# An image tower with a sort inside: weight preparation moved under the sort, the last norm's affine part folded into the output weights, filler matmuls in the attention, and gates without a GpSimd power

## What was changed

It is several edits at once.

- **Last norm.** Its gain and shift leave GpSimd. `normalise` on ScalarE writes straight into `normed` and raises `res_ready`. `w_out` is multiplied by the gain (a column of `norm_cols`), and shift @ `w_out` is added to `out_b`.
- **Weight preparation.** The 14 loads and all products for the biases move from the start of attention into the tokenizer: loads behind the keys' on SyncE's queue, scaling right ahead of the first sort pass (`weights_ready`), seven small matmuls on TensorE after step 3, copies out after split 18 (`weight_sums`). Weights lie in a buffer that the graph program later uses again.
- **Last split.** Split 47 goes after pass 188 of 193, like all others; conv3 of group 15 stands ahead of all eight banks.
- **Filler matmuls.** `keep_warm(bank)` is three 128x128 products of the identity with itself into a free bank. It stands at eight places of TensorE's attention step, in most ahead of a wait; some waits are moved up for it.
- **Node rows.** Each group's table is also stored as one tensor `node_rows`, 768 bytes in a piece; mix_experts loads that instead of two tables.
- **Gates.** The power becomes 12 small VectorE operations in a row (`rsqrt`); GpSimd only issues the 128 gathers, with no wait. Of chunks with more than 16 blocks ScalarE now weights the last two groups, and VectorE sums them ahead of the next chunk's gates.

The diff's core:

```diff
             def between():
                 passes[0] += 1
                 at, rest = divmod(passes[0], PASSES_A_SPLIT)
-                if rest == 0 and at < len(splits) - 1:
+                if rest == 0 and at < len(splits):
                     split_layer(*splits[at])
+                    if at == 18:
+                        weight_sums()
...
             cur[0] = 1
+            weights_ready()
...
-            for i in range(EARLY_BANKS):
-                rank(i)
-            split_layer(*splits[-1])
-            for i in range(EARLY_BANKS, B // BANK):
+            for i in range(B // BANK):
                 rank(i)
...
             def normalise(k, g, par):
                 act.wait_ge(S(f"scaled_mean{k}"), g + 1)
+                if k == 3:
+                    after(act, S(f"res_out{par}"), 8 * (g - par))
                 src = r[0][par] if k == 0 else r[k]
+                to = normed[par] if k == 3 else src
...
-                turns = ((deviation, 0, 0), (deviation, 3, 4), (gain, 0, 0), (shift, 0, 0), (gain, 3, 4), (shift, 3, 4),
+                turns = ((deviation, 0, 0), (deviation, 3, 4), (gain, 0, 0), (shift, 0, 0),
...
+            def keep_warm(bank):
+                for _ in range(3):
+                    mm(bank[:, 0:128], ident[:, :], ident[:, :], **one)
...
                 if c:
+                    after(pe, S("table"), C)
+                    keep_warm(B7)
                     pe.wait_ge(S("n2"), C + 1)
-                    after(pe, S("table"), C)
...
                 if c:
+                    after(pe, S("resT_sb"), A + 1 if a else 0)
+                    after(pe, S("gelu"), C)
+                    keep_warm(B01)
                     pe.wait_ge(S("n2T_sb"), C + 1)
...
                     hidden_layer(0).then_inc(S("hid_ps0"), 1)
+                    keep_warm(B7)
                     pe.wait_ge(S("gelu_chunk1"), C + 1)
...
+                    keep_warm(B7)
                     for k in (2, 3):
                         pe.wait_ge(S("gelu" if k == 2 else f"gelu_chunk{k}"), C + 1)
...
+                    pe.wait_ge(S("ctx_sb"), B + 1)
+                    keep_warm(B5)
                     pe.wait_ge(S("qs"), B + 1)
...
+                if b_:
+                    pe.wait_ge(S("prob"), B + 1)
+                    keep_warm(B34)
                 if c:
                     pe.wait_ge(S("mlpT"), C + 1)
...
+                    keep_warm(B34)
                     pe.wait_ge(S("O"), B + 1)
...
+                    pe.wait_ge(S("hnew"), C + 1)
+                    keep_warm(B7)
                     pe.wait_ge(S("z"), C + 1)
...
+                    sp.dma_start(d["node_rows"][:, bass.ds(g * GB * 24, GB * 24)], tabg[par][:, :, :].rearrange("p b c -> p (b c)")).then_inc(S(f"table_out{par}"), 16)
...
+            def rsqrt(to, x, whole, part):
+                did(v.tensor_scalar(whole.bitcast(I32), x.bitcast(I32), 1, None, ALU.logical_shift_right))
+                ready()
+                did(v.tensor_copy(part, whole.bitcast(I32)))
+                ready()
+                did(v.tensor_scalar(to.bitcast(I32), part, -1.0, float(0x5F3759DF), ALU.mult, ALU.add))
+                ready()
+                for _ in range(3):
+                    did(v.tensor_tensor(part, to, to, ALU.mult))
+                    ready()
+                    did(v.scalar_tensor_tensor(part, part, -0.5, x, ALU.mult, ALU.mult))
+                    ready()
+                    did(v.scalar_tensor_tensor(to, part, 1.5, to, ALU.add, ALU.mult))
+                    ready()
...
             for q, b in enumerate(chunks):
+                if q:
+                    for g in by_act[q - 1]:
+                        mix(g, weighted=True)
                 gates(q, b)
...
+            for q, b in enumerate(chunks):
+                for k in range(b.start, b.stop):
+                    pool.indirect_dma_start(seg[:, k, :], None, d["edge_state"], bass.IndirectOffsetOnAxis(ap=end_i[:, k:k + 1], axis=0))\
                         .then_inc(S(f"ends{q}"), 16)
```

More of the change, by code:

```diff
@@ L284, in _ @@
                     stage(level, j)
-            for k, g in splits[passes[0] // PASSES_A_SPLIT + 1:-1]:
+            for k, g in splits[passes[0] // PASSES_A_SPLIT + 1:]:
                 split_layer(k, g)
@@ L404, in _ @@
                 step(s, s % 2, True, s >= 1, s >= 2)
+            mm, one = nc.tensor.matmul, dict(start=True, stop=True)
+            pe.wait_ge(S("w_ready"), 1)
+            for k in range(2):
+                mm(prep_ps[:, 128 * k:128 * k + 128], shift1[:, :], w_qkv[:, k, :], **one)
+                mm(prep_ps[:, 256 + k:257 + k], w_qkv[:, k, :], cols[:, 1:2], **one)
+            for m in range(2):
+                mm(prep_ps[:, 258 + m:259 + m], w_1[0:LAT, 128 * m:128 * (m + 1)], cols[0:LAT, 3:4], **one)
+            last = mm(prep_ps[:, 260:260 + LAT], shift_out[:, :], w_out[:, :], **one)
+            last.then_inc(S("bias_ps"), 1)
             with pe.Fori(0, PAIRS) as i:
@@ L1990, in mix_experts @@
         one = n.sb("of_each_node", [128, 4, B])
-        con = n.sb("minus_half_each", [128, 1, B])
         block = ctx.enter_context(nc.Block())
+        by_act = [[g for g in range(b.start // GB, b.stop // GB)][-2 if b.stop - b.start > 2 * GB else -1:] for b in chunks]
         by_head = lambda a: a.rearrange("p b (h e) -> p b h e", e=EXPERTS)
@@ L2096, in gates @@
                 ready()
-                v.tensor_scalar(var, var, 1.0 / 16, EPS, ALU.mult, ALU.add).then_inc(S("variance"), 1)
-                if q:
-                    mix(last_group(chunks[q - 1]), weighted=True)
-                dve.wait_ge(S("rstd"), q + 1)
+                did(v.tensor_scalar(var, var, 1.0 / 16, EPS, ALU.mult, ALU.add))
+                ready()
+                rsqrt(rstd, var, pen, mean)
                 did(v.tensor_tensor(sums, sums, wide16(rstd), ALU.mult))
@@ L2139, in _ @@
                 v.tensor_copy(one[:, 0, b], one[:, 2, b]).then_inc(S("mix_weights"), 1)
-                for g in range(b.start // GB, last_group(b)):
+                for g in range(b.start // GB, by_act[q][0]):
                     mix(g)
-            mix(last_group(chunks[-1]), weighted=True)
+            for g in by_act[-1]:
+                mix(g, weighted=True)
         @block.scalar
@@ L2158, in _ @@
         @block.gpsimd
         def _(pool):
-            pool.memset(con[:, 0, :], -0.5).then_inc(S("pow_constant"), 1)
-            pool.wait_ge(S("pow_constant"), 1)
-            MEANWHILE = 14
-            def fetch(q, first, last=B):
-                for b in range(chunks[q].start, chunks[q].stop)[first:last]:
-                    pool.indirect_dma_start(seg[:, b, :], None, d["edge_state"], bass.IndirectOffsetOnAxis(ap=end_i[:, b:b + 1], axis=0))\
-                        .then_inc(S(f"ends{q}"), 16)
@@ L2192, in program @@
             blocks_below = ctx.enter_context(nc.sbuf_tensor("blocks_below", [128, B], F32))
[L2193 removed]
+            shared = ctx.enter_context(nc.sbuf_tensor("weights_then_scans", [128, sum(math.prod(w) for w in WEIGHT_SHAPES)], F32))
+            weights = views(shared, WEIGHT_SHAPES)
+            cur = tokenizer_and_sort(nc, d, keys, block_of, blocks_below, weights)
             planes = [ctx.enter_context(nc.sbuf_tensor(f"table_plane{i}", [128, KS, HS, 16], F32R)) for i in range(2)]
```

220 lines of the change are left out of this document (91 added, 129 removed).

## The computation

```python
# 1 tokenizer: three convolutions, a LayerNorm in front of each, and one behind the last
h = relu(conv1(layernorm(x, ln0_g, ln0_b)))
h = relu(conv2(layernorm(h, ln0_g, ln0_b)))
h = relu(conv3(layernorm(h, ln1_g, ln1_b)))
res = concat([h[:, :t, :], h[:, t:, :]], axis=2)
res = layernorm(res, ln1_g, ln1_b)
h = res @ out_w + out_b
# 2 attention block: one local head, seven linear heads, MLP of 256
h = h + attention_and_mlp(plain_layernorm(h))
# 3 graph-gated mixture of experts: 16384 nodes, 262144 random edges + loops
z = plain_layernorm(h)
scores = mean_over_heads(layernorm(gat(z, edges)))   # segment softmax by destination
out = h + sum over the top 2 of 4 experts of softmax(scores) * expert(z)
```

## Baseline

| | us |
|---|---|
| median of 3 runs | 3702.98 |
| their range | 3699.12 to 3703.38 |
| the profiled execution's own time | 3694.92 |
| its span in the profile | 3692.9 |

### Profiler output for the unedited kernel

One profiled execution on the slowest core, in us unless ns is written; L12 is line 12 of the kernel. 1 busy time (PEld: TensorE's weight loads), 2 busy tenths in 40 slices (PEclk: granted clock), 3 DMA queues, 4 the chain that ended last, 5 costly groups with the idle time before them and its releaser, 6 DMA issues. The chain is left out here.

```text
span 3692.9 us, 43820 instructions
## 1 busy us (share of the span) xinstructions
PE 3048.5 (83%) x13746; PEld 2369.7 (64%) x13746; DVE 2641.2 (72%) x5178; ACT 1963.7 (53%) x5584; POOL 2579.4 (70%) x2156
## 2 busy tenths in 40 slices
PE   5999999988637888874999999999999999997000
PEld 4777777766525665652777777777777777776000
DVE  6899999986636655552557777777778777777367
ACT  4767778766314545552555555555555555554012
POOL 4667777775267766775777777777777777776584
PEclk9999999999757888886999999999999999999555
DMA  2000000010031211102122323223223222321733
GB/s 98 18 15 29 20 23 29 29 29 27 31 109 36 42 40 32 33 20 56 59 65 52 87 82 87 70 84 87 82 61 95 75 82 61 85 84 39 149 108 77
DMA packets 176062, 220.36 MB, mean 60 GB/s; under 512 B 112467, under 2 KB 142610, under 8 KB 167922
## 3 DMA queue, kind: packets, MB, share of 16 engines
q10 hardware_dynamic: 23184, 121.65, 9.3%
q1 hardware_dynamic: 99106, 76.64, 7.5%
q0 software_dynamic: 53568, 19.73, 4.5%
HBM read 128.40 MB, written 71.06 MB: 54 GB/s over the span
## 5 line engine op out<-in xcount | busy, mean ns | idle before, releaser
L1541 POOL DMA_INDIRECT gathered<-scratch_node_src,gather_index x1280 | 1253.8, 980 | 405.1 <-issue 389.8
L1603 PE MATMUL rows_ps<-table_plane,window_hot 128*128 128x512 f32 x6144 | 1484.2, 400 | 29.6 <-ACT quarter_rows L1708 22.3
L1603 PEld LDWEIGHTS rows_ps<-table_plane,window_hot 128*128 128x128 f32 x6144 | 1151.0, 189 | 357.7 <-issue 61.8
L387 PE MATMUL conv_out<-conv_in,w_conv 128*128 128x512 f32 x3600 | 886.8, 409 | 88.8 <-DVE conv_in L192 51.0
L387 PEld LDWEIGHTS conv_out<-conv_in,w_conv 128*128 128x128 f32 x3600 | 694.0, 193 | 280.9 <-issue 86.9
L1655 ACT ACTIVATE near_squared<-source_rows,window_rows 128x256 f32<-128x256 f32 x768 | 348.5, 502 | 457.0 <-PE rows_ps L1603 456.6
L1789 DVE TENSOR_SCALAR window_hot<-source_rows,window_rows 128x256 fp32r<-128x256 f32 x768 | 250.9, 368 | 299.7 <-PE rows_ps L1603 298.1
L224 DVE TENSOR_TENSOR keys<-keys 128x1024 f32<-128x1024 f32 x232 | 417.8, 1841 | 40.4 <-DMA keys<-keys 37.4
L1804 DVE COPY_PREDICATED rows_ps<-window_bits,rows_ps 128x512 f32<-128x512 int32 (+1 forms) x768 | 427.6, 557 | 17.9 <-PE rows_ps L1603 4.7
L549 POOL TENSOR_TENSOR stat<-stat,minus_half 128x8 f32<-128x8 f32 x64 | 134.8, 2107 | 273.5 <-ACT stat L473 273.5
L1658 ACT ACTIVATE window_hot<-near_squared,one_column 128x512 fp32r<-128x512 f32 x384 | 277.6, 723 | 12.5
(11 more groups left out here) (333 smaller groups left out, 4248.0 us busy)
## 6 DMA issues: line engine op xcount, KB each, us to landing
source_rows<-scratch_src_rows ACTq DMA_DIRECT2D x32, 1536.0 KB, 7.5
scratch_edge_state<-state ACTq DMA_DIRECT2D x32, 768.0 KB
gathered<-scratch_node_src,gather_index POOLq DMA_INDIRECT x1280
scratch_expert_out<-expert_out ACTq DMA_DIRECT2D x16, 1024.0 KB
ring<-gathered SPq DMA_DIRECT2D x32, 400.0 KB, 3.0
x_raw<-in_x_dram ACTq DMA_DIRECT2D x16, 768.0 KB, 4.0
scratch_res<-normed ACTq DMA_DIRECT2D x16, 512.0 KB, 2.6
res_group<-scratch_res SPq DMA_DIRECT2D x16, 512.0 KB
```

Source lines behind the costliest of these rows:

```text
L387: m = nc.tensor.matmul(out[:, bank, :].rearrange("p (b j) -> p b j", j=J), wt(a), src[par][:, b, :, dd, kh:kh + J], start=(i == 0 and q == ...
L1541: pool.indirect_dma_start(stage[par][:, f, :], None, d["node_src"], off(ap=idx[par][:, f:f + 1], axis=0))\
L1603: m = mm(gps[b % 2][:, t, :], pick_hot[b % 2][:, k, 128 * t:128 * t + 128], planes[plane][:, k, :, :].rearrange("p h c -> p (h c)"), start ...
```

## Expected

TensorE and VectorE were taken as nearly full in the tokenizer, no engine in attention, TensorE in the unchanged graph. Terms -35 - 11 - 41 - 17 = -104 gave 3591, plus 8.1 to the median: 3599, range 3568 to 3650.

## Timing with the edit

The edit saved 2.9% of the run time.

The changed kernel takes **3591.63 us** (median of 4 runs, 3591.19 to 3593.83), the kernel before 3701.05 in runs of the same chip: a ratio of 0.9706, 95% interval 0.9689 to 0.9723. The forecast was 3599, with a range of 3568 to 3650. The profiled execution has a span of 3589.6 us against 3692.9.

A forecast was written before the change was run, and what follows sets the result against it.

The forecast's parts named there:

- The tokenizer's sort: Tokenizer: taking the last norm's gain and shift off GpSimd saves TensorE waits of 21.5 less 2.8 for small products: 19 us.
- My 0.54: Tokenizer's sort: each busy microsecond of GpSimd costs VectorE's half passes about 0.54 us, from 10.8 / 19.87.
- TensorE bounds the tokenizer: Rival, tokenizer: the 19 us of saved waits reappear at the next layer change, total 3618; chance 15%.
- The tokenizer's end: Last split earlier, conv3 under the sort passes, VectorE's 17.73 us wait goes: 1011.3 instead of 1028.0, -16.7 us.
- the wait that the change adds: Tokenizer's end: VectorE waits about 2 us for GpSimd's shift at the moved split; over 5 would mean wrong.
- The attention's start: First gathers gate the start; without weight loads all moves up by 10.5 us and set-up: -11, between -9 and -13.
- The attention's steps: Fillers hold TensorE's clock; steps go from 36.0 to GpSimd's bound of 33.0 in 14 full ones: -41 us.
- GpSimd binds sooner: Rival, attention steps: GpSimd waits on others more often once TensorE is fast; half the gain, 3619; chance 18%.
- Steps at 33 with a clock above 0.95: Sign that the forecast is right: attention's steps at 33 us, clock above 0.95, and triplets of 0.73 us.
- the other rival: Attention steps: the triplets don't hold the clock, steps gain nothing and pay up to 1.5 each; 3650; chance 13%.
- The rival that all triplets are a price: Attention steps: triplets run at 1.2 GHz ahead of ready work, +5.4 us a step, total 3726; chance 3%.
- The mix: Gathers run through without powers between, then VectorE bounds: 3675.8 instead of 3692.9, -17 us, between -13 and -22.

The follow-up runs named there:

- experiment 3: Changed kernel with the last norm's multiplication and addition on GpSimd again, on top of the folded ones: 3629.49 us.
- experiment 4: Changed kernel with the last split late again, after four banks of counts, and conv3 of the last group between banks 3 and 4: 3601.74 us.
- experiment 5: Kernel before, 26 first gathers ahead of the weights' wait: 3693.70 us. Where cited for the power: changed kernel with gates' power on GpSimd again, 3614.13 us.
- experiments 1 and 2: Changed kernel without fillers 3613.80 us, with one product per place 3600.25; kernel before with only the eight triplets and their moved waits 3677.03 us.
- experiment 7: Changed kernel with GpSimd's projection-bias addition cut to one sample of eight: 3579.34 us; added on VectorE instead: 3577.54. Further variants moved another addition or dropped three triplets.
- experiment 1: Changed kernel without its eight filler triplets: 3613.80 us; with one product in place of three: 3600.25 us.

## Looking back

### Why the prediction was right, and where it was wrong

The total was right, and two of its terms were wrong by 23 us each, one too small and one too large. That the sum hit is chance. The boundaries of the programs, forecast at 993, 1613 and 3356, stand at 974, 1619 and 3363.

**The tokenizer's sort was mis-sized: 19 us, measured 37.** At the end of group 14's conv3, ahead of the tail, TensorE is at 917.2 instead of 954.5. I had the mechanism (experiment 3) but cut it off at the TensorE waits that I could list. Those I had about right, 21.5: idle time fell by 23. But I took the matmuls as fixed at 0.2416 us. With the waits gone their mean between the first one and that point fell from 0.2456 to 0.2418, at a clock of 0.99 instead of 0.97: the matmuls' own time fell by 12. The rest is a start 2 us earlier. The price of GpSimd's work was too low as well. My 0.54 divides by all of the 19.87 us of the earlier trace rows, but only these four operations in that stretch are wide:

```profile
562.97 4.41 POOL L562 TENSOR_TENSOR relu<-relu,ln_gain 128x1536 f32<-128x1536 f32 x1
567.46 4.36 POOL L568 TENSOR_TENSOR relu<-relu,ln_shift 128x1536 f32<-128x1536 f32 x1
571.77 3.39 POOL L562 TENSOR_TENSOR relu<-relu,ln_gain 128x1024 f32<-128x1024 f32 x1
575.24 3.26 POOL L568 TENSOR_TENSOR relu<-relu,ln_shift 128x1024 f32<-128x1024 f32 x1
```

The others are on 8 elements, as are all in the stretch of 9.54 us. A half pass took 1.19 us there, and with the small ones taken as free, which is an estimate, 10.8 over the 15.4 us of the wide ones is 0.70. The rival "TensorE bounds the tokenizer" fell: TensorE does bound it up to 868, but its waits were saved and didn't come back. The small products cost 1.65 us instead of 2.8, and the prepared weights nothing that the runs can tell.

**The tokenizer's end held**: -16.7 forecast; from that conv3 to the last count it is 18.0 less. One step inside it missed: the wait that the change adds was to be about 2 us and is 8.2, since VectorE now runs ahead of TensorE; I had named over 5 as a sign that something is wrong. It cost nothing more, because all of it is VectorE's lead. With the norm's work back (experiment 3) the last count ends at 1018.0, with the late split (experiment 4) at 985.6: of the 55 us the norm is worth 45, the early split 13, together less than their sum. Another 2.8 us lie between the last count and the attention's first instruction (1.6 instead of 4.3); before, the last group's shift ended only with the last count and its store came behind, which I take for the cause without a run for it.

**The attention's start held**: 11.6 against 11, by the mechanism named (experiment 5), of which 2 are lost again behind it.

**The attention's steps were mis-sized: 41 us, measured 18.0 in the twelve steps and 18.6 from the second group's first transposes to the last group's.** The cause was right: the fillers hold the clock (experiments 1 and 2), at 0.97 for the 0.82 of the earlier trace rows. The next bound was right for the full late steps: GpSimd, 33.0 forecast, 33.3 measured, shown by experiment 7. The failing step is the subtraction: I took 33.0 from the mean of 36.0 for all 14 steps. The last three steps had been at 34.3 to 34.5 and went to 33.3, 34.9 and 33.3, which is about 0.6 each; and the first two, in which VectorE counts keys in blocks (25.2 us busy), went from 38.1 and 37.2 to 38.8 and 37.8. They are 37.4 and 37.5 without triplets (experiment 1) and 36.5 and 35.3 with less of GpSimd (experiment 7); which chain binds them was not followed further. Half the gain is what the rival "GpSimd binds sooner" was priced at, but its mechanism isn't seen: GpSimd was to wait more often, and its idle time in the twelve steps fell from 118 to 101 us. "Steps at 33 with a clock above 0.95" came true from the fifth of the twelve on, and not for each.

The rule that I set beside the other rival, from the Trainium skill (TensorE: Matmul & The Clock Gate, "A second HAM failure mode: psum-queue depth-cycling"), tells of short idle times that make the clock swing; the runs agree with it, 0.83 without fillers, 0.85 with one product, 0.97 with three. They also answer what the rows before could not, that work put into the idle times ends it. **The rival that all triplets are a price** fell: a triplet takes 0.83 to 0.94 us at full clock (0.73 forecast), and only single ones 1.60. In the first two of the twelve steps they are one, of 1.4 and 0.3 us.

**The mix held**: the third chunk gets its rows 120.3 us into the stage (132.1 before, 121 forecast), 106.5 us from there to the end against 105.8, the stage 17.3 shorter against 17. `rsqrt` costs 2.88 us a chunk instead of 2.6. The power alone is worth 20.8 (experiment 5), more than the whole 17.3: the joined table and ScalarE's second group were to help the stage and, with the power on GpSimd, leave it 3.6 us longer than before. They were not tried apart.

### What to carry to other kernels

When a wait of TensorE goes, count its work at the higher clock as well as the idle time. Price a bound step by step where the steps differ, not against their mean. Fillers must be judged by what happens without them: one product in a place did little, and three triplets behind which no wait was to be seen were worth 9 us, since two of them were hiding one. With another 1.3 us a step off GpSimd they were worth nothing.

### What the runs showed of the hardware

- GpSimd's wide operations made VectorE's half passes 0.70 us longer for each microsecond of theirs. With 116 us more of GpSimd up to group 14's conv3 (631.1 against 514.7; about 30 of them because its other operations took longer) the half passes take 82 us more (431.6 against 350.0), which agrees with the 0.70 estimated from the wide operations of the earlier trace rows. VectorE as a whole is busy 74 us longer, as its casts (L207) got shorter, 1.22 instead of 1.76 us each, which was not followed up. The Trainium skill (GPSIMD Engine Reference, "8. Key points") says that GpSimd shares its SBUF interfaces with VectorE and contends with instructions that have two SBUF inputs; the half passes are such, 1.90 us each in the one run and 1.55 in the other, so the trace agrees.
- Less work can keep TensorE busy for longer: 2114 instructions at a clock of 0.85 took 372.0 us, 2499 at 0.97 took 370.1.
